# A gated cross-attention block with its feed-forward on one core: the first pair's normalisation ended on VectorE, a newly written order of steps, and the last half store from another queue

## The chip, the core and the metric

The kernel runs on 1 core of one Trainium2 chip. A core has TensorE (PE in the profile), which multiplies matrices, VectorE (DVE), ScalarE (ACT) and GpSimd (POOL), which work element by element, and SyncE (SP), which here only starts transfers. Each engine works through its own instructions in the order in which they are written and waits at semaphores for the others. The metric is the device time of one execution in microseconds (us), as a median over runs.

## What is computed

The inputs are `x` and `ctx` (16 batches x 64 tokens x 512), two scalar gates and three f16 weight matrices. Cut to what matters:

```python
x = x + tanh(g_xattn) * autocorrelation(layernorm(x), ctx, ctx)
x = x + tanh(g_ffn) * ffn(layernorm(x))

# autocorrelation(Q, K, V), for each channel:
corr = ifft(fft(Q) * conj(fft(K))).real      # over the 64 tokens
w, idx = top_k(corr, 8);  w = softmax(w)
out = sum_i w_i * V[min(idx_i + position, 63)]
# ffn(x): (silu(x @ W_gate.T) * (x @ W_up.T)) @ W_down.T,  hidden width 1792
```

## The kernel before

The 16 batches are handled as 8 **pairs** of 2 x 64 = 128 tokens (p = 0 to 7), and each pair goes through the same chain of steps. The Fourier transforms are matrix products with constant tables. For pair p the steps are, with a second number for the part where a step has several:

- `stats1`, `rstd1`, `q_norm`: mean and variance (DVE, lines 759 and 761); three small POOL instructions, which add epsilon (L578), take the power -1/2 (L580) and make the shift -mean*rstd (L583); then x*rstd + shift on ACT (L642).
- `kspec`, `qspec` on PE give the spectra (L928 for the first three pairs in f32, L920 after that in f16 with high and low parts), `kcopy` and `vcopy` on ACT take them out of PSUM, `prod` on DVE multiplies them (L782), `lags` on PE turns them back (L993, L1001, L1014 to L1016).
- `max`, `sub`, `match`, `sub8`, `mask`, `total` on DVE and `exp`, `exp8` on ACT make the weights of the eight best lags. `kspec` of the next pair takes the PSUM bank that `lags` filled, so it waits for `match` and `sub`.
- The weights are scaled (`scale`), transposed (`wt` on PE and `w_hi` on ACT for the first pair; `w_rows_hi`, `w_rows_lo` and the DMA `w_t` for the others), transformed (`wspec`, L1031 and L920), multiplied (`mix_prod`, DVE), split in f16 parts (`m_hi`, `m_lo`) and turned back (`mix`, L1048, L1056, L1071). `residual` adds them to x and takes the second statistics.
- `rstd2`, `xn`: the second normalisation, again three POOL instructions and one of ACT (L642). The result is transposed: `xt` on PE (L1079) for the first pair, the DMA `x_t` for the others. The first pair does all this in two halves of 64 tokens.
- The feed-forward has four parts: `gate` and `up` on PE (L937), `tanh` (ACT), `silu` and `hid` (DVE, L898 and L906), `h_hi` (ACT), `h_lo` (POOL), then `down` on PE (L1121), `out` on DVE (L911) and `store` (L567). A `gate` of part 2 or 3 writes the PSUM bank that `hid` of the part two before it reads, and so waits for that `hid`. The last pair's `out` and `store` go in two column halves, both stored from SP's queue.

What sets the order is one written list, ORDER (lines 173 to 230). Each engine's program walks the list and emits the steps that belong to it, so the list fixes the sequence on every engine. `warm` is a filler of matrix products on zeros that runs while PE has nothing to do. ON_VECTOR names the steps that go to DVE where two engines could take them.

## Time and profile before

| | us |
|---|---|
| median of 3 runs | 213.95 |
| lowest and highest run | 213.7, 213.95 |
| span of the profiled execution (first to last instruction) | 212.1 |
| PE busy within the span | 203.6 |
| DVE, ACT, POOL busy | 135.7, 131.4, 122.4 |

The page gives the profiled execution's span; the device time of the runs is 1.85 us above it, which lies outside the first and the last instruction. PE's granted clock is 9 tenths or more in every slice, and 1.00 in every stretch that was asked for, which is the higher of its two levels (1.2 and 2.4 GHz). "Busy" counts an instruction from its start to its modelled end, so one that overlaps its successor is not counted twice. A wait is shown with what ended it.

### The profile page before, as it was taken

To read this page: it belongs to the slowest core of one execution; us is meant where nothing else is said; L and a number is where in the kernel's file an instruction comes from. 1 tells how busy PE (TensorE), PEld (TensorE's weight loads), DVE (VectorE), ACT (ScalarE), POOL (GpSimd) and SP (SyncE) were. 2 spreads that over 40 slices of the span, in tenths; PEclk is the share of its full clock that TensorE was granted. 3 is DMA by queue.
4 is the path that set the end of the run, shared out by engine and by line. 5 is a ranking of instruction groups with operands and counts; after the bars stand their busy time and mean duration, and the time that the engine had idled before them with its cause. 6 is when DMAs were issued, how large, how long until landed. Compare 5 with 4: busy or idle time off the path is not lost.

```text
span 212.1 us, 6601 instructions
## 1 busy us (share of the span) xinstructions
PE 203.6 (96%) x2700; PEld 147.8 (70%) x2700; DVE 135.7 (64%) x408; ACT 131.4 (62%) x207; POOL 122.4 (58%) x151
## 2 busy tenths in 40 slices
PE   7889799999999999999999999999999999999993
PEld 2344369855398866795689665896598669859992
DVE  2499978977987884689478933898454426412411
ACT  2581776789897989697947894986335713502220
POOL 1200658588598977589848596797724734610430
PEclk9999999999999999999999999999999999999999
DMA  6999986420222201002011211120213300211001
GB/s 154 338 416 434 389 297 137 106 44 12 49 35 47 25 3 38 14 3 51 0 28 30 49 28 25 53 53 2 71 31 66 134 3 0 77 25 53 5 0 51
DMA packets 20734, 17.89 MB, mean 84 GB/s; under 512 B 16096, under 2 KB 16992, under 8 KB 20320
## 3 DMA queue, kind: packets, MB, share of 16 engines
q1 hardware_dynamic: 20704, 17.47, 27.5%
q8 instruction: 21, 0.34, 0.7%
q14 instruction: 9, 0.07, 0.1%
HBM read 10.65 MB, written 2.10 MB: 60 GB/s over the span
## 4 chain that ended last, share of the span: by engine, by line
PE 89%; DVE 5%; ACT 1%; DMA 1%; issue 1%; POOL 1%; DVEq 0%; POOLq 0%
PE psum L937 48%; PE psum L1121 23%; PE psum L920 6%; PE psum L1071 3%; PE psum L928 2%; PE psum L1056 2%; DMA x_sb<-x 1%; PE psum L1048 1%; PE psum L1014 1%; DVE top L792 1%; DVE probs L814 1%; DVE raw_stats L759 1%; PE psum L1016 1%; PE psum L1015 1%; DVE prod L782 1%
## 5 line engine op out<-in xcount | busy, mean ns | idle before, releaser
L937 PE MATMUL psum<-xt_hi,wu 128*128 128x128 f16 (+1 forms) x504 | 54.0, 213 | 0.0
L937 PE MATMUL psum<-xt_lo,wu 128*128 128x128 f16 (+1 forms) x504 | 54.0, 213 | 0.0
L937 PE MATMUL psum<-xt_hi,wg 128*128 128x128 f16 (+1 forms) x504 | 54.0, 213 | 0.0
L937 PE MATMUL psum<-xt_lo,wg 128*128 128x128 f16 (+1 forms) x504 | 53.9, 213 | 0.0
L632 POOL TENSOR_TENSOR hid_lo<-hid,hid_hi 128x512 f16<-128x512 f32 (+2 forms) x32 | 33.6, 1055 | 28.8 <-ACT hid_hi L750 28.7
L937 PEld LDWEIGHTS psum<-xt_hi,wg 128*128 128x128 f16 x504 | 44.8, 98 | 5.6 <-issue 5.0
L937 PEld LDWEIGHTS psum<-xt_hi,wu 128*128 128x128 f16 x504 | 45.0, 98 | 3.2 <-issue 2.4
L937 PEld LDWEIGHTS psum<-xt_lo,wu 128*128 128x128 f16 x504 | 45.1, 98 | 0.7
L937 PEld LDWEIGHTS psum<-xt_lo,wg 128*128 128x128 f16 x504 | 45.0, 98 | 0.6
L1121 PE MATMUL psum<-wd,hid_hi 128*128 128x512 f16 (+1 forms) x126 | 43.3, 356 | 0.0
L1121 PE MATMUL psum<-wd,hid_lo 128*128 128x512 f16 (+1 forms) x126 | 43.3, 355 | 0.0
L743 ACT ACTIVATE act<-psum 128x512 f32<-128x512 f32 (+2 forms) x32 | 17.2, 538 | 27.7 <-PE psum L937 27.7
L898 DVE SCALAR_TENSOR_TENSOR act<-act,psum 128x512 f32<-128x512 f32 (+2 forms) x32 | 19.7, 614 | 15.6 <-ACT act L743 15.5
L618 POOL TENSOR_TENSOR mixed_lo<-mixed,mixed_hi 128x512 f16<-128x512 f32 x20 | 23.0, 1161 | 3.2 <-ACT mixed_hi L721 3.1
L906 DVE TENSOR_TENSOR hid<-act,psum 128x512 f32<-128x512 f32 (+2 forms) x32 | 19.8, 619 | 6.9 <-PE psum L937 4.9
L911 DVE SCALAR_TENSOR_TENSOR x_sb<-psum,scales,x_sb 128x512 f32<-128x512 f32 (+1 forms) x9 | 6.1, 688 | 27.7 <-PE psum L1121 27.7
L750 ACT ACTIVATE hid_hi<-hid 128x512 f16<-128x512 f32 (+2 forms) x32 | 18.1, 569 | 7.8 <-DVE hid L906 7.7
L693 ACT ACTIVATE v_turned<-v_spec 32x1024 f32<-32x1024 f32 x20 | 21.1, 1055 | 0.5
L578 POOL TENSOR_SCALAR var_eps<-mean_var 128x1 f32<-128x1 f32 (+1 forms) x17 | 4.2, 244 | 27.4 <-DVE mean_var L761 26.6
L1121 PEld LDWEIGHTS psum<-wd,hid_hi 128*128 128x128 f16 x126 | 12.3, 98 | 10.9 <-issue 0.8
L1121 PEld LDWEIGHTS psum<-wd,hid_lo 128*128 128x128 f16 x126 | 12.3, 98 | 9.6
L602 POOL TENSOR_TENSOR prod_lo<-prod,prod_hi 128x512 f16<-128x512 f32 x12 | 13.8, 1160 | 8.1 <-ACT prod_hi L699 8.0
(95 smaller groups left out, 340.9 us busy)
## 6 DMA issues: line engine op xcount, KB each, us to landing
wg<-w_gate SPq DMA_DIRECT2D x1, 1792.0 KB, 8.9
wu<-w_up SPq DMA_DIRECT2D x1, 1792.0 KB, 12.8
wd<-w_down SPq DMA_DIRECT2D x1, 1792.0 KB, 16.9
out<-x_sb SPq DMA_DIRECT2D x7, 256.0 KB, 2.3
x_sb<-x SPq DMA_DIRECT2D x4, 256.0 KB, 4.8
ctx_sb<-ctx SPq DMA_DIRECT2D x4, 256.0 KB, 4.8
ctx_sb<-ctx SPq DMA_DIRECT2D x1, 1024.0 KB, 18.6
x_sb<-x SPq DMA_DIRECT2D x1, 1024.0 KB, 20.6
```

Source lines behind the costliest of these rows:

```text
L602: nc.gpsimd.tensor_tensor(prod_lo[:, e, n, :], prod[:, n, :], prod_hi[:, e, n, :], ALU.subtract).then_inc(split_sems["p_lo", False], 1)
L618: nc.gpsimd.tensor_tensor(mixed_lo[:, e, n, :], mixed[:, n, :], mixed_hi[:, e, n, :], ALU.subtract).then_inc(split_sems["m_lo", False], 1)
L632: nc.gpsimd.tensor_tensor(hid_lo[:, e, first:end, tok], hid32[:, n % 2, 0:ffn_cols(p, n)].rearrange("p (a t) -> p a t", a=end - first), hi ...
L693: nc.scalar.activation(v_turned[to:to + 32, e, :, :], v_spec[first:first + 32, e, :, :], ACT.Copy).then_inc(v_turns, 1)
L743: nc.scalar.activation(act32[:, n % 2, 0:cols], psum[:, gate_bank(p, n), 0:cols], ACT.Tanh, scale=0.5).then_inc(tanh_done, 1)
L750: nc.scalar.activation(hid_hi[:, e, first:end, tok], hid32[:, n % 2, 0:ffn_cols(p, n)].rearrange("p (a t) -> p a t", a=end - first), ACT.C ...
L898: nc.vector.scalar_tensor_tensor(a, a, 1.0, psum[:, gate_bank(p, n), 0:cols], ALU.add, ALU.mult).then_inc(silu_done, 1)
L906: nc.vector.tensor_tensor(hid32[:, n % 2, 0:cols], act32[:, n % 2, 0:cols], psum[:, up_bank(p, n), 0:cols], ALU.mult).then_inc(hid_done, 1)
L920: last = nc.tensor.matmul(psum[:, banks[b], :], consts[rows(b), forward(name, part)], data[rows(b), :], start=data is high and part == 0, ...
L937: last = nc.tensor.matmul(psum[:, bank, a * n:(a + 1) * n], w[:, k, m * P:(m + 1) * P], xt[:, e, k, tok], start=(k == 0 and part == 0), st ...
L1071: last = nc.tensor.matmul(psum[rows(b), mix_bank(p, b), :], mix_matrix(m, part), data[:, e, 2 * m + b, :], start=(n + m + part == 0), stop ...
L1121: last = nc.tensor.matmul(down_psum(p, h), hid[:, e, m, :], wd[:, m, cols], start=(m == 0 and part == 0), stop=(m == MT - 1 and part == 1))
```

## The change

1. For pair 0, `q_norm` and both parts of `xn` are one DVE instruction, (x - mean)*rstd (TENSOR_SCALAR with two per-row operands). POOL's shift for them goes, and so does ACT's instruction. New semaphores (`first_eps`, `first_rstd`, `first_normed`) carry this; the count of the other pairs' waits is shifted by it (`others`).
2. ORDER is another list. It moves steps of all pairs on all five queues.
3. The second column half of the last pair is stored from ACT's queue, with a semaphore of its own.
4. `w_whole` (pair 0's transposed weights) takes the place of one half of `v_turned`; the transposed normalised tokens `xt_hi`, `xt_lo` have four buffers in place of two; `h_hi` waits for the parts of `down` and no longer for the whole. Helpers for groups of pairs (GROUPS, `group_of`, `first_step`, `ffn_steps`) are written in, with groups of one pair, so that their counts equal the earlier ones.

```diff
-STEPS = 4
+GROUPS = tuple((p,) for p in range(PAIRS))
...
-ON_VECTOR = (("scale", 0, 0), ("scale", 0, 1),)
+ON_VECTOR = (("scale", 0, 0), ("scale", 0, 1), ("q_norm", 0, 0), ("xn", 0, 0), ("xn", 0, 1))
...
-    w_whole = sb("w_whole", [P, 2, D])
+    w_whole = v_turned[:, 0, :, :]
...
-    xt_hi = sb("xt_hi", [P, 2, KT, P], f16)
-    xt_lo = sb("xt_lo", [P, 2, KT, P], f16)
+    xt_hi = sb("xt_hi", [P, 4, KT, P], f16)
+    xt_lo = sb("xt_lo", [P, 4, KT, P], f16)
...
                 if step == "turn" and p in MOVED:
                     sp.wait_ge(v_copied, copies(p))
+                    if p == 2:
+                        sp.wait_ge(w_spectra, nth("wspec", 0, 1))
...
                 if step == "store":
-                    for h, cols in enumerate(halves(p)):
-                        sp.wait_ge(out_ready, p + h + 1)
-                        sp.dma_start(outv[:, p:p + 1, cols], x_sb[:, p:p + 1, cols]).then_inc(stored, 16)
-            sp.wait_ge(stored, 16 * (PAIRS + 1))
+                    cols = halves(p)[0]
+                    sp.wait_ge(out_ready, p + 1)
+                    sp.dma_start(outv[:, p:p + 1, cols], x_sb[:, p:p + 1, cols]).then_inc(stored, 16)
+            sp.wait_ge(stored, 16 * PAIRS)
+            sp.wait_ge(half_stored, 16)
...
+            def inverse_deviation(source, n, tok, stats_done, count, eps_done, done):
+                pool.wait_ge(stats_done, count)
+                nc.gpsimd.tensor_scalar_add(var_eps[tok, n:n + 1], mean_var[tok, source, 1:2],
+                                            EPS).then_inc(eps_done, 1)
+                pool.wait_ge(eps_done, count)
+                nc.gpsimd.tensor_tensor(rstd[tok, n:n + 1], var_eps[tok, n:n + 1], minus_half[tok, :],
+                                        ALU.pow).then_inc(done, 1)
...
-                if step == "rstd1":
-                    normalisers(e, e, slice(0, P), stats1, eps1, rstd1, shift1, p + 1)
+                if step == "rstd1" and p == 0:
+                    inverse_deviation(e, e, slice(0, P), stats1, 1, first_eps[0], first_rstd[0])
+                if step == "rstd1" and p > 0:
+                    normalisers(e, e, slice(0, P), stats1, p + 1, eps1, rstd1, shift1, p)
...
                 if step == "h_hi":
...
                     if p >= 2:
-                        act.wait_ge(down_done, p - 1)
...
+                        act.wait_ge(down_step, hidden_free(p, n))
+                    nc.scalar.activation(hidden(hid_hi, p, n), hidden32(p, n), ACT.Copy).then_inc(hid_high, 1)
+                if step == "store_half":
+                    act.wait_ge(out_ready, PAIRS + 1)
+                    nc.scalar.dma_start(outv[:, p:p + 1, halves(p)[1]], x_sb[:, p:p + 1, halves(p)[1]])\
+                      .then_inc(half_stored, 16)
...
+            def normalise(to, p, tok, source, n, rstd_done, count, done):
+                dve.wait_ge(rstd_done, count)
+                nc.vector.tensor_scalar(to, x_sb[tok, p, :], mean_var[tok, source, 0:1], rstd[tok, n:n + 1],
+                                        ALU.subtract, ALU.mult).then_inc(done, 1)
...
+                if step == "q_norm" and mine:
+                    normalise(normed[:, e, :], p, slice(0, P), e, e, first_rstd[0], p + 1, first_normed[0])
+                if step == "xn" and mine:
+                    normalise(xn[rows(n), :], p, rows(n), 2 + e, shift2_col(p, n), first_rstd[1], n + 1, first_normed[1])
...
                     if p == 0:
                         pe.wait_ge(whole_first, 16)
-                        pe.wait_ge(normed1, 1)
+                        pe.wait_ge(first_normed[0], 1)
```

Three places show how the new list moves instructions. The names in the rows are the tiles that an instruction writes and reads; the line numbers of the second fence of each place are those of the changed file.

The first place is DVE at pair 0's second half and pair 1's products, from `match:0.1` on (MATCH_REPLACE). Before:

```order
L814 MATCH_REPLACE probs<-top,psum 128x64 x4
L818 TENSOR_REDUCE total<-expo 128x4
L821 RECIPROCAL inv_total<-total 128x4
L869 TENSOR_SCALAR scales<-gates_tanh 128x1
L870 TENSOR_SCALAR scales<-gates_tanh 128x1
L797 TENSOR_TENSOR expo<-psum,top 128x4x64
L846 SCALAR_TENSOR_TENSOR mixed<-psum,k_spec 128x512
L846 SCALAR_TENSOR_TENSOR mixed<-psum,v_spec 128x512
L782 TENSOR_TENSOR prod<-psum,k_spec 128x512
L826 SCALAR_TENSOR_TENSOR expo<-probs,expo 128x4x64
L782 TENSOR_TENSOR prod<-psum,k_spec 128x512
L879 SCALAR_TENSOR_TENSOR x_sb<-psum,scales,x_sb 64x512
```

And now, from the same step on:

```order
L904 MATCH_REPLACE probs<-top,psum 128x64 x4
L908 TENSOR_REDUCE total<-expo 128x4
L911 RECIPROCAL inv_total<-total 128x4
L916 SCALAR_TENSOR_TENSOR expo<-probs,expo 128x4x64
L959 TENSOR_SCALAR scales<-gates_tanh 128x1
L960 TENSOR_SCALAR scales<-gates_tanh 128x1
L840 BN_STATS raw_stats<-x_sb 128x6
L842 BN_AGGR mean_var<-raw_stats 128x2
L936 SCALAR_TENSOR_TENSOR mixed<-psum,k_spec 128x512
L936 SCALAR_TENSOR_TENSOR mixed<-psum,v_spec 128x512
L872 TENSOR_TENSOR prod<-psum,k_spec 128x512 x2
L922 TENSOR_TENSOR probs<-expo,inv_total 128x4x128
```

The mask of the second half (`expo<-probs,expo`) has left its place between the two products of pair 1, its `sub` has gone ahead of `match:0.1`, and the statistics of pair 2 (BN_STATS) have come behind the mask from ahead of `match:0.1`.

The second place is PE around pair 2's first transform (`psum<-ctx_sb,consts`), which waits for pair 1's `match`. Before:

```order
L1023 MATMUL psum<-ident,probs 128x128 x4
L1031 MATMUL psum<-w_whole,consts 128x512 x2
L1079 MATMUL psum<-ident,xn 128x64 x4
L928 MATMUL psum<-ctx_sb,consts 128x512 x2
L1048 MATMUL psum<-mixed,consts 64x512 x2
```

And now:

```order
L1119 MATMUL psum<-ident,probs 128x128 x4
L1127 MATMUL psum<-v_turned,consts 128x512 x2
L1019 MATMUL psum<-ctx_sb,consts 128x512 x2
L1175 MATMUL psum<-ident,xn 128x64 x4
L1144 MATMUL psum<-mixed,consts 64x512 x2
```

The transposes of the normalised tokens (`xt:0`, `psum<-ident,xn`) have moved from ahead of that transform to behind it.

The third place is PE at pair 3's query transform (`qspec:3`, `psum<-q_hi,consts` and `q_lo`) before:

```order
L1056 MATMUL psum<-mixed,consts 64x512 x2
L920 MATMUL psum<-q_hi,consts 128x512 x2
L920 MATMUL psum<-q_lo,consts 128x512 x2
L920 MATMUL psum<-q_hi,consts 128x512 x2
L1056 MATMUL psum<-mixed,consts 64x512 x2
```

And now:

```order
L1011 MATMUL psum<-q_hi,consts 128x512 x2
L1011 MATMUL psum<-q_lo,consts 128x512 x2
L1011 MATMUL psum<-q_hi,consts 128x512 x2
L1011 MATMUL psum<-w_hi,consts 128x512 x2
L1011 MATMUL psum<-w_lo,consts 128x512 x2
L1011 MATMUL psum<-w_hi,consts 128x512 x2
```

`qspec:3` stood between the two parts of `mix:1`; now it stands directly ahead of `wspec:2`. Such neighbours were three before (`wspec:1` and `kspec:3`, `qspec:4` and `wspec:3`, `wspec:5` and `kspec:7`) among the 17 f16 transforms, and are six now (`wspec:1` and `kspec:3`, `qspec:3` and `wspec:2`, `qspec:4` and `wspec:3`, `qspec:5` and `wspec:4`, `wspec:5` and `qspec:6`, `wspec:6` and `qspec:7`).

## Rows read from the trace of the kernel before

**Rows 1.** The page: busy time and share of each engine; PE in 40 slices.

```profile
PE 203.6 (96%) x2700; PEld 147.8 (70%) x2700; DVE 135.7 (64%) x408; ACT 131.4 (62%) x207; POOL 122.4 (58%) x151
PE   7889799999999999999999999999999999999993
```

**Rows 2.** PE's waits: engine, line, whom it waited for, us in total, times, longest.

```profile
PE psum L1031 <- ACT w_whole L711: 1.4, 2, 0.7
PE psum L950 <- DVE hid_lo L756: 1.2, 1, 1.2
PE psum L928 <- ACT normed L642: 0.8, 1, 0.8
```

**Rows 3.** A stretch: length, busy PE, PEld, DVE, ACT, POOL, clock, DMA share, GB/s.

```profile
28.10:208.70 180.60, 180.41 (x2599) 137.31 (x2598) 115.19 (x322) 116.22 (x182) 116.17 (x133) 1.00 0.18 43
```

**Rows 4.** The chain that ended last, near its start: start, us, what.

```profile
4.99 0.58 POOL rstd L580
...
5.66 0.28 POOL shift L583
5.96 0.82 ACT normed L642
...
6.91 1.99 PE psum L928 x8
```

**Rows 5.** Timeline of DVE, 3 to 26 us: start, duration, line, operation, tiles.

```profile
3.58 0.69 DVE L759 BATCH_NORM_STATS2 raw_stats<-x_sb 128x6 f32<-128x512 f32 x1 [2.46 <-DMA x_sb<-x]
...
18.51 0.42 DVE L826 SCALAR_TENSOR_TENSOR expo<-probs,expo 128x256 f32<-128x256 f32 x1
18.84 0.68 DVE L782 TENSOR_TENSOR prod<-psum,k_spec 128x512 f32<-128x512 f32 x1
...
21.62 1.15 DVE L792 MAX8 top<-psum 128x8 f32<-128x64 f32 x8
22.80 0.69 DVE L797 TENSOR_TENSOR expo<-psum,top 128x512 f32<-128x512 f32 x1
23.41 0.08 DVE L814 MATCH_VALUE_LOAD probs<-top,psum 128x8 f32 x1
...
25.00 0.68 DVE L846 SCALAR_TENSOR_TENSOR mixed<-psum,k_spec 128x512 f32<-128x512 f32 x1
```

**Rows 6.** Timeline of PE, 24 to 26 us.

```profile
24.07 0.40 PE L1079 MATMUL psum<-ident,xn 64*128 64x64 f32 x4
25.14 1.13 PE L928 MATMUL psum<-ctx_sb,consts 64*128 64x512 f32 x4 [0.67 <-DVE probs L814]
```

**Rows 7.** The chain again, from 65 us on.

```profile
65.87 1.40 PE psum L920 x12
...
76.89 0.75 PE psum L920 x6
77.64 1.89 PE psum L937 x32
...
82.12 1.79 PE psum L937 x32
```

**Rows 8.** Timeline of DVE from 208 us: the two halves of the last `out`.

```profile
208.24 0.92 DVE L911 SCALAR_TENSOR_TENSOR x_sb<-psum,scales,x_sb 128x256 f32<-128x256 f32 x2 [4.88 <-PE psum L1121]
```

**Rows 9.** Timeline of SP's queue from 208 us: the two half stores.

```profile
208.75 0.33 SPq L567 DMA_DIRECT2D out<-x_sb  x1
...
209.52 0.33 SPq L567 DMA_DIRECT2D out<-x_sb  x1
```

**Rows 10.** All stores (line 567): us from issue to landing.

```profile
DMA to landing us min/median/max: 1.7/2.3/2.5
```

**Rows 11.** DMA issues of the first microsecond: KB, us to landing.

```profile
x_sb<-x SPq DMA_DIRECT2D x1, 256.0 KB, 2.8
```

**Rows 12.** Line 826 by form: ns min/median/max, first and last start.

```profile
L826 DVE SCALAR_TENSOR_TENSOR probs<-probs,expo x7: 681/692/1658, 27.0 to 146.8; 128x512 f32<-128x512 f32 x7
```

**Rows 13.** Groups by form: busy us, mean ns, idle before.

```profile
L906 DVE TENSOR_TENSOR hid<-act,psum 128x512 f32<-128x512 f32 x23 | 15.8, 687 | 6.4 <-PE psum L937 4.9 <-issue 0.7 <-DVE act L898 0.5
```

294 lines of the change are left out of this document (170 added, 124 removed).

## The prediction

> **What bounds the kernel now.** I read the page first. PE is busy for 203.6 us of a span of 212.1 [rows 1], and its slices are full but for the first seven and the last one. Between 28.1 and 208.7 us it is busy for 180.41 of 180.60 us at the full granted clock, while DVE, ACT and POOL are each busy for about 115 [rows 3]. So time can be won in three places only: PE's waits before 28 us, the 3.4 us after its last product, and what PE itself spends in between beyond the products. The list of waits names the first: 1.4 us in two waits for the transposed weights (L711), 0.8 for the first normalisation and 1.2 for the very first memset [rows 2]; with 0.67 for `match` of pair 1 [rows 6] these are most of the idle time of the head.
>
> **The first normalisation.** The reciprocal deviation is ready at 4.99 + 0.58 = 5.57 us. Then come POOL's shift, ACT's 0.82 us and a handover of 0.13, and PE starts `qspec:0` at 6.91 [rows 4], 1.34 after 5.57. Now one DVE instruction stands there. Its kind (one tensor from SBUF, 512 elements a row) is not in the trace. The nearest row is the statistics over the same tile, 0.69 us [rows 5]; the lower bound is 0.42, what DVE takes for half the elements [rows 5]. I take 0.69, with 0.05 before it and 0.14 after it as at ACT's place: 0.88 us, `qspec:0` at 6.45, **0.46 earlier** (0.73 with 0.42). PE is free for it by then: it waited 0.8 us for this instruction before [rows 2], so since about 6.1.
>
> The rows show no one-source DVE operation of that size, and the 0.69 is that of other operations. The Trainium skill, page "VectorE: DVE Perf Modes", section "Mode 2×_2P — use both read ports for one tensor", says that an f32 operation on one SBUF tensor with scalars runs two elements a cycle; by it the duration is near the lower bound, and the predicted time would be 0.27 lower.
>
> **Does it reach the end of the head?** From there to the first `gate` (at 28.1 us before) the path goes through DVE: `prod:0`, the weights of the first half, `wt`, `w_hi`, `wspec`, `mix_prod`, the products of pair 1, `lags:1`, then `max`, `sub`, `match` of pair 1, and `kspec:2`. I replayed this with the durations of the rows. ACT now does `exp:0` ahead of both `kcopy:1`, so the weights come earlier still; the second filler of PE (`warm`) starts earlier with the lags it follows and holds up `wt:0` by 0.1 at most; the two waits of 0.7 for `w_hi` stay. The new order adds one gain: the mask of the second half no longer stands between the two products of pair 1, which takes 18.84 - 18.51 = 0.33 us out ahead of `lags:1` [rows 5]. `max`, `sub` and `match` follow unchanged (1.18 + 0.61 + 1.59 by their starts [rows 5]). So `kspec:2` starts 0.46 + 0.33 = 0.79 earlier, 24.35 against 25.14 [rows 6].
>
> Then the order gives a part back. `xt:0` (0.40 us) ran inside the wait for `match` before, at 24.07 [rows 6]; now it stands behind `kspec:2`, on the path. DVE's new `xn:0` comes in time for that place: it is issued behind `match`, at about 24.3, and PE asks at 25.4. **The head: 0.46 + 0.33 - 0.40 = 0.39 us** (0.66 with the short instruction).
>
> **PE between 28 and 208 us.** The products are the same, but their neighbours are not. One f16 transform of six products alone takes 0.75 us; two side by side take 1.40, not 1.50 [rows 7], which is 0.10 for each neighbour won. Coming back from a transform, the first 32 products of `gate` or `up` take 1.89 us, elsewhere 1.79 [rows 7]: 0.10 for each return. By the two lists the 17 transforms stand in 14 blocks before and in 11 now, 3 x 0.10 = 0.30; the returns from a transform or `mix` to the feed-forward are 17 before and 15 now, 0.20. **Together 0.50.** Both sizes are small and each rests on a difference of rows, so I bound the term from 0 to 0.6. The other moves of `gate`, `up` and `down` cost nothing as long as their covers last.
>
> **The covers.** From the products between a step that feeds the other engines and the step that needs the result, I compared what PE has to do in between. Most covers are a microsecond or more above what DVE, ACT and POOL need by the rows. Tight ones are: `lags:5` to `kspec:6`, 4.44 us, against max 1.18, match 1.59, sub 0.69, with `silu:3` now between them (0.69 at most) and handovers, 4.3; `out:2` ahead of `gate:3.1`, level within 0.1; `xn:0.1` ahead of `xt:0.1`, 0.3 to 1. For these I take off **0.25 us**, an estimate: about 0.1 at each. A loss from 0 to 1 is possible.
>
> **The tail.** The two halves of `out` take DVE from 208.24 to 209.16 [rows 8]. The first store is issued 0.03 after its half is done, at 208.75; the second only at 209.52, 0.36 after its half [rows 9], because SP still has the first in hand. From ACT's queue, which is idle, it can go at 209.20: **0.32 earlier**. The transfer itself (1.7 to 2.5 us [rows 10]) stays. Nothing in this trace was ever issued from ACT. The first transfer of SP's queue landed after 2.8 us [rows 11], 0.5 above a store's median, so the bound on the other side is a loss of 0.2.
>
> **Nothing for the rest.** `w_whole` in `v_turned`, four token buffers and finer waits of `h_hi` change no wait that PE has: the buffers they guard have been free for a pair's length. The new wait of `turn:2` for `wspec:0.1` on SP's queue stands ahead of `w_t:2`, but it ends near 23 us and `turn:2` is issued past 34. `gates:0` and `q_norm:1` now stand ahead of `exp:0` on ACT; `q_norm:1` waits for POOL's shift until about 10.5, so `exp:0` ends near 11.7, and DVE comes to its mask at about 11.8: no cost, with 0.1 in hand.
>
> **Sum.** 0.39 + 0.50 + 0.32 - 0.25 = 0.96 us off the span of 212.1, so 211.1, and with the 1.85 us that lie outside, off the median 213.95: **213.0**.
>
> **Rivals.**
> - *Only the head holds.* The differences of rows 7 are an effect of the modelled ends and return nothing, and ACT's queue is as slow as SP's. Then 0.39 - 0.25 = 0.14 remains: 213.8, no change that can be told. For it speaks that PE shows 99.9% busy in that stretch; against it, that starts and not ends give the 0.10.
> - *DVE comes late to `hid`* (slower). In the new list `gate` waits for a `hid` with only one `up` part, 1.79 us, between them at four places (`gate:3.3`, `gate:4.3`, `gate:5.3`, `gate:7.2`); before, no such cover was under 3.58. `hid` takes 0.69 [rows 13] and handovers 0.12, so PE waits from the point at which DVE is more than 0.98 behind. One block of `match` too much in front of it (1.59) costs 0.6 at each place, 2.4 in all: 213.95 - 1.21 + 2.4 = 215.1. Against it: by my replay DVE waits for PE at these places, and it is busy for 64% of the span.
> - *DVE and POOL get in each other's way at the new instructions.* Line 826, which takes 0.69 us, took 1.66 once [rows 12]. If `xn:0.1`, which ends a wait for POOL just as POOL goes on to the scaling of pair 1, loses the same 0.97, it ends at about 32.2 and `xt:0.1` is late by 0.2 or less; `q_norm:0` and `xn:0` find POOL idle. Time 213.2. The Trainium skill, page "SBUF — State Buffer", section "SBUF: two separate sides", gives the rule for it: the two engines share a pair of ports which one instruction holds to its end. By that rule, the trace agrees in its one long row, and the loss stays inside my range.
>
> **How the numbers follow.** My forecast, a gain of 0.5 to 1.5 us, has 0.64, the third rival inside it. More than 1.5, with the short instruction and no cover lost (0.66 + 0.50 + 0.32 = 1.48 at the edge), has 0.06. Only the head, between 213.5 and 214.35, has 0.17. The late `hid` has 0.13; from its price downwards, one place late would only eat the gain. A measurement of this kernel tells a change from about 0.2%, 0.43 us. So faster 0.70, same 0.17, slower 0.13. The range goes from 212.3 (the short instruction, and all bounds at their better ends: 213.95 - 1.6) to 214.1, inside the second case; about 0.2 is left out.
>
> **What would show it.** Right: the first `normed` product of PE near 6.3, `kspec:2` near 24.3 and the first `gate` near 27.6; the stretch from there to PE's last product shorter than 180.6 by some 0.25 to 0.5 with no new wait; the last half store issued 0.05 after its `out`. Wrong: waits of PE for DVE at `gate` (L937's new line) or for POOL at `lags`, a landing time from ACT's queue near 3 us, or a first `gate` at 28 in spite of an early `qspec:0`.

## The result: slower by 0.8%, with five new waits of PE

The changed kernel takes **215.43 us** (median of 6 runs, 215.01 to 216.51) against 213.95 (6 runs) and a forecast of 213.0: ratio 1.008, 95% interval 1.0053 to 1.0107. Two of its six executions had a granted clock of 0.992 over the span and took 216.5; the median of the others, with a clock of at least 0.996 ("at full clock" below), is 215.2. The profiled execution took 215.12, with a span of 213.3 against 212.1 before, so the rows below account for 1.2 us.

The page of the changed kernel, busy time and PE's slices (as [rows 1]):

```profile
PE 203.7 (95%) x2700; PEld 148.9 (70%) x2700; DVE 135.5 (64%) x411; ACT 128.4 (60%) x204; POOL 121.7 (57%) x148
PE   7989699999999999999999899999999999999993
```

PE does the same work, and slices 5 and 23 (counted from 1) have lost a digit, slice 2 has won one. The head is the smaller part. VectorE's normalisation and PE's start, in their timelines:

```profile
5.42 0.55 DVE L846 TENSOR_SCALAR normed<-x_sb,mean_var,rstd 128x512 f32<-128x512 f32 x1 [1.09 <-POOL rstd L662]
...
5.44 1.36 PE L1019 MATMUL psum<-ctx_sb,consts 64*128 64x512 f32 x4 [0.25 <-DMA ctx_sb<-ctx]
6.63 1.03 PE L1019 MATMUL psum<-normed,consts 64*128 64x512 f32 x4
```

`qspec:0` starts at 6.63 instead of 6.91, no longer held by its normalisation. `kspec:2` starts at 24.32 against 25.14 [rows 6], the first `gate` at 27.48 against 28.07. **The head has won 0.59 us.** Of this, 0.38 lies ahead of `prod:0` (7.70 against 8.08) and 0.21 behind it. The first part hangs on the landing of `ctx` too: the kernel before with nothing but its last store moved (e12) starts `prod:0` at 7.75, and the changed kernel in a second profile (e15) at 7.55, with the first `gate` at 27.70. From there to PE's last product, the view by stretches, and the list of PE's waits (columns as in [rows 2, 3]):

```profile
27.48:210.10 182.62, 180.35 (x2599) 138.24 (x2598) 113.89 (x323) 115.44 (x182) 117.68 (x133) 1.00 0.19 45
```

```profile
PE psum L1127 <- ACT v_turned L793: 1.4, 2, 0.7
PE psum L1019 <- DVE probs L904: 1.3, 1, 1.3
PE psum L1046 <- DVE hid_lo L837: 1.2, 1, 1.2
PE psum L1011 <- issue: 1.1, 2, 0.6
PE psum L1011 <- DMA w_lo<-w_lo_rows: 0.7, 1, 0.7
PE psum L1019 <- DMA ctx_sb<-ctx: 0.2, 1, 0.2
PE psum L1110 <- POOL prod_lo L683: 0.2, 1, 0.2
PE psum L1175 <- DVE xn L846: 0.2, 1, 0.2
```

PE is busy for 180.35 of 182.62 us; before it was 180.41 of 180.60 [rows 3]. The difference is five waits: `xt:0.1` (L1175) 0.17, `lags:2` (L1110) 0.20, `wspec:1` (L1011) 0.51 at 40.9, `kspec:6` (L1011) 0.63 at 107.1 and `wspec:5` (L1011, for the DMA) 0.74 at 118.2, together **2.25 us**. Behind the last half of `out`, which ends at 209.71 + 0.92 = 210.63, the span lasts 2.67 us against 2.94 (212.1 - 209.16). So -0.59 + 2.02 - 0.27 = 1.16, the span's difference within rounding.

**First chain, 30 to 41 us.** Timelines of POOL and DVE:

```profile
29.84 1.07 POOL L662 TENSOR_TENSOR rstd<-var_eps,minus_half 128x1 f32<-128x1 f32 x1
30.88 1.04 POOL L689 TENSOR_TENSOR probs<-probs,inv_total 128x512 f32<-128x512 f32 x1
```

```profile
29.79 0.69 DVE L916 SCALAR_TENSOR_TENSOR probs<-probs,expo 128x512 f32<-128x512 f32 x1 [0.34 <-ACT expo L784]
30.94 1.26 DVE L846 TENSOR_SCALAR xn<-x_sb,mean_var,rstd 64x512 f32<-64x512 f32 x1 [0.46 <-POOL rstd L662]
32.23 0.69 DVE L872 TENSOR_TENSOR prod<-psum,k_spec 128x512 f32<-128x512 f32 x1
```

POOL's power takes 1.07 us beside `mask:1` (0.57 elsewhere), then `xn:0.1` takes 1.26 beside POOL's scaling (`xn:0`: 0.53). They end 0.43 and 0.28 us behind the other engine's instruction. `prod:2` starts at 32.23 (31.21 before); `p_lo:2`, `lags:2`, `w_rows_lo:1` and its transfer, and `wspec:1` come after it. How much of the 0.51 at `wspec:1` belongs to this chain is open: its last transfer landed at 37.29 + 3.12 = 40.41, just as PE came free, and PE started 0.52 later for nothing that the profile shows. In e10 and e16 `xn:0.1` takes the same 1.26, and the wait at `wspec:1` is absent in the one and 0.13 in the other.

**Second chain, 102 to 107 us.** DVE, then POOL:

```profile
102.03 1.15 DVE L882 MAX8 top<-psum 128x8 f32<-128x64 f32 x8 [1.99 <-PE psum L1112]
103.22 0.95 DVE L892 TENSOR_TENSOR expo<-top 128x64 f32<-128x64 f32 x1
104.09 0.08 DVE L904 MATCH_VALUE_LOAD probs<-top,psum 128x8 f32 x1
...
105.68 0.68 DVE L987 SCALAR_TENSOR_TENSOR act<-act,psum 128x512 f32<-128x512 f32 x1
106.28 0.68 DVE L887 TENSOR_TENSOR expo<-psum,top 128x512 f32<-128x512 f32 x1
```

```profile
100.71 3.38 POOL L699 TENSOR_TENSOR mixed_lo<-mixed,mixed_hi 128x512 f16<-128x512 f32 x3
```

`sub8:5` (L892) has a median of 0.23 us. Here it takes 0.95 and ends 0.08 us behind the third of POOL's `m_lo:4` (104.09). In the new list it stands between `max:5` and `match:5`, so `match` and `sub:5`, which `kspec:6` waits for, come 0.73 late.

**Third chain, 108 to 118 us.** SP's queue:

```profile
112.57 1.19 SPq L623 DMA_TRANSPOSE w_hi<-w_hi_rows  x1
113.82 1.25 SPq L623 DMA_TRANSPOSE w_lo<-w_lo_rows  x1
```

`kcopy:6` stands ahead of `w_rows_hi:5` on ACT, so both transfers are issued late, and `w_t:5.1` lands 4.1 us after its issue; the other thirteen transposing transfers of weights take 2.4 to 3.5. `wspec:5`, which the new list brought forward, waits. After 2.5 us the transfer would have landed at 116.3, and PE came free for `wspec:5` at 118.19 - 0.74 = 117.45: without the late landing this wait would not be there. It does not follow from the late `kspec:6` either, for it stays where that delay is gone (e3, e4).

### The profile page after: what moved, and what is told of

It reads as the page before. It is cut to its first block, busy times and chain, and to the rows that moved or that the text cites. A ratio compares the mean times of both kernels' runs of the same rounds, so it can differ in the third digit from the quotient of the medians.

```text
span 213.3 us, 6596 instructions
## 1 busy us (share of the span) xinstructions
PE 203.7 (95%) x2700; PEld 148.9 (70%) x2700; DVE 135.5 (64%) x411; ACT 128.4 (60%) x204; POOL 121.7 (57%) x148
## 3 DMA queue, kind: packets, MB, share of 16 engines
q1 hardware_dynamic: 20560, 17.34, 27.6%
## 4 chain that ended last, share of the span: by engine, by line
PE 78%; DVE 9%; DMA 4%; issue 3%; ACT 3%; POOL 2%; SPq 0%; DVEq 0%; ACTq 0%
PE psum L1033 41%; PE psum L1221 23%; PE psum L1011 6%; PE psum L1167 3%; DMA w_lo<-w_lo_rows 2%; PE psum L1152 2%; DMA ctx_sb<-ctx 2%; PE psum L1019 2%; DVE raw_stats L840 2%; DVE probs L904 2%; DVE prod L872 1%; DVE top L882 1%; ACT k_spec L768 1%; PE psum L1110 1%; DVE x_sb L969 1%
## 5 line engine op out<-in xcount | busy, mean ns | idle before, releaser
L1033 PE MATMUL psum<-xt_hi,wg 128*128 128x128 f16 (+1 forms) x504 | 53.5, 213 | 0.0
L1033 PE MATMUL psum<-xt_lo,wg 128*128 128x128 f16 (+1 forms) x504 | 53.4, 213 | 0.0
L1033 PE MATMUL psum<-xt_hi,wu 128*128 128x128 f16 (+1 forms) x504 | 53.4, 213 | 0.0
L1033 PE MATMUL psum<-xt_lo,wu 128*128 128x128 f16 (+1 forms) x504 | 53.3, 213 | 0.0
L1033 PEld LDWEIGHTS psum<-xt_hi,wg 128*128 128x128 f16 x504 | 44.8, 98 | 4.4 <-issue 3.6
L1033 PEld LDWEIGHTS psum<-xt_hi,wu 128*128 128x128 f16 x504 | 44.9, 98 | 3.1 <-issue 2.1
L1033 PEld LDWEIGHTS psum<-xt_lo,wg 128*128 128x128 f16 x504 | 45.0, 98 | 0.4
L1033 PEld LDWEIGHTS psum<-xt_lo,wu 128*128 128x128 f16 x504 | 45.0, 98 | 0.1
L714 POOL TENSOR_TENSOR hid_lo<-hid,hid_hi 128x512 f16<-128x512 f32 (+2 forms) x32 | 33.1, 1040 | 19.2 <-ACT hid_hi L829 19.2
L768 ACT ACTIVATE k_spec<-psum 64x1024 f32<-64x1024 f32 x14 | 14.2, 1014 | 1.6 <-PE psum L1011 1.4
```

What stands on the lines that cost most here:

```text
L714: nc.gpsimd.tensor_tensor(hidden(hid_lo, p, n), hidden32(p, n), hidden(hid_hi, p, n), ALU.subtract).then_inc(hid_low, 1)
L768: nc.scalar.activation(k_spec[rows(n), e, :, :], psum[0:L, k_bank(p, 0):k_bank(p, 1) + 1, :], ACT.Copy, scale=SPEC).then_inc(k_copied, 1)
L1033: last = nc.tensor.matmul(o, w[:, k, m * P:(m + 1) * P], moving, start=(k == 0 and part == 0), stop=(k == KT - 1 and part == 1))
```

## The experiments

Theory: the waits come from VectorE and GpSimd holding each other up, in places where the new list left no cover. Rivals: the new instructions themselves cost the time; the list's covers (what PE has to do between a step that feeds the other engines and the step that needs the result) are too short whoever does what; the clock.

| kernel | median, us (runs) | ratio to before, 95% interval | median at full clock |
|---|---|---|---|
| e1_old_list | 213.19 (12) | 0.9944 (0.9921 to 0.9968) | 213.18 |
| e2_new_list | 214.84 (12) | 1.0036 (1.0004 to 1.0068) | 214.76 |
| e3_sub8_later | 216.17 (12) | 1.0047 (1.0004 to 1.0090) | 214.96 |
| e4_no_low_part | 215.51 (12) | 1.0049 (1.0018 to 1.0081) | 214.66 |
| e5_rows_first | 215.26 (12) | 1.0042 (1.0010 to 1.0074) | 214.78 |
| e6_mask_later | 215.03 (12) | 1.0032 (0.9995 to 1.0069) | 214.67 |
| e7_xt_back | 215.73 (12) | 1.0048 (1.0013 to 1.0084) | 214.86 |
| e8_all | 213.73 (12) | 0.9989 (0.9953 to 1.0026) | 213.57 |
| e9_old_mask | 213.39 (12) | 0.9971 (0.9953 to 0.9988) | 212.86 |
| e10_filler | 215.81 (6) | 1.0094 (1.0064 to 1.0125) | 215.81 |
| e12_store_alone | 214.00 (11) | 1.0012 (0.9998 to 1.0026) | 213.91 |
| e13_stats_later | 214.89 (12) | 1.0055 (1.0028 to 1.0082) | 214.89 |
| e14_spliced | 214.50 (12) | 1.0027 (1.0001 to 1.0053) | 214.41 |
| e15_after_again | 215.38 (12) | 1.0057 (1.0022 to 1.0092) | 215.36 |
| e16_filler_again | 215.05 (12) | 1.0051 (1.0022 to 1.0079) | 215.05 |

The kernel before ran in the same rounds each time; its median at full clock was 214.06 with e1 to e4, 214.05 with e5 to e8, 213.83 with e9 to e13 and 213.94 with e14 to e16. Between kernels of different rounds a difference of 0.2 us tells nothing.

**e1: the changed code with the old list.**

```diff
-ON_VECTOR = (("scale", 0, 0), ("scale", 0, 1), ("q_norm", 0, 0), ("xn", 0, 0), ("xn", 0, 1))
+ON_VECTOR = (("scale", 0, 0), ("scale", 0, 1), ("q_norm", 0, 0))
-ORDER = the new list
+ORDER = the list of before, and store_half:7 at its end
```

> The changed kernel with the list of steps of before: pair 0's first normalisation stays one VectorE instruction, its second normalisation goes back to ScalarE (with GpSimd's shift), the last half store stays on ScalarE's queue. Theory (the new list costs the time, through five waits of PE that sum to 2.25 us): here those waits are absent. The head keeps 0.28 us (first query transform at 6.63 instead of 6.91; without the new list the mask still stands between the two products of pair 1), the tail keeps 0.27: 213.95 - 0.55 = 213.4 us, between 213.1 and 213.7. Rival (the VectorE instruction and ScalarE's store are themselves the loss): 214.5 or more.

213.19 us, below both kernels: neither VectorE's `q_norm:0` nor ScalarE's store is the loss (both parts of `xn` are back on ScalarE here). Its stretch behind the first `gate`:

```profile
27.46:208.00 180.54, 180.42 (x2599) 137.42 (x2598) 114.95 (x321) 116.26 (x182) 116.34 (x133) 1.00 0.19 47
```

0.12 us of waits there, against 0.19 before the change.

**e2: the old code with the new list.** The diff is ORDER alone, without `store_half:7`.

> The kernel before with the new list alone: both normalisations of pair 0 by GpSimd's shift and ScalarE, both half stores from SyncE's queue. Theory (two of the three chains of waits come from the list alone, at the sixth key transform, 0.63 us, and the fifth weight transform, 0.74; the third comes from VectorE's second normalisation standing beside GpSimd's scaling): the first two stay, the third (0.88 us in three places) mostly goes. Head: 0.33 won by the mask, 0.40 lost by the transposes. 213.95 + 1.37 + 0.07 - 0.2 = 215.2 us, between 214.9 and 215.6. Rival (the new list's covers are too short everywhere, whoever normalises): all five waits stay and the head gains nothing, 216.0 or more.

214.84, a little under the forecast. Its trace has the waits at `kspec:6` (0.62) and `wspec:5` (0.61) and none at `xt:0.1`, `lags:2` or `wspec:1`; but this profiled execution has a stretch at the lower clock ahead of those three (its rows stand at e10 below). The small subtraction is as long as in the changed kernel:

```profile
104.74 0.95 DVE L799 TENSOR_TENSOR expo<-top 128x64 f32<-128x64 f32 x1
```

The list alone makes the second and the third chain. That the first needs VectorE's `xn:0.1` is shown by e8, at full clock: with `xn:0.1` on ScalarE neither `xt:0.1` nor `lags:2` waits.

**e3: `sub8:5` moved out of the gating chain.**

```diff
-max:5 m_lo:4.2 sub8:5 match:5 exp8:5
+max:5 m_lo:4.2 match:5
...
-sub:5 total:5 exp:5 kspec:6 hid:3
+sub:5 sub8:5 exp:5 exp8:5 kspec:6 hid:3 total:5
```

> The changed kernel with one small VectorE instruction moved: pair 5's eight subtractions (L892, 128x64, both inputs in SBUF) stand behind the large subtraction of the same pair and no longer between max and match; its exponential and the sums move with it. In the changed kernel this instruction took 0.95 us, beside GpSimd's subtraction of the low parts, against 0.2 elsewhere, ahead of the match that the sixth key transform waits for. Theory (it is held by GpSimd's instruction, and match, which reads PSUM, is not): match starts at 103.2, the wait of 0.63 before the sixth key transform goes, the one before the fifth weight transform (0.74) stays: 215.43 - 0.63 = 214.8 us. Rival (match or the large subtraction is held as long in its place, or the feed-forward's silu between them is the cause): the wait stays within 0.2, 215.3.

```profile
102.45 1.15 DVE L882 MAX8 top<-psum 128x8 f32<-128x64 f32 x8 [2.00 <-PE psum L1112]
103.63 0.09 DVE L904 MATCH_VALUE_LOAD probs<-top,psum 128x8 f32 x1
...
106.43 0.21 DVE L892 TENSOR_TENSOR expo<-top 128x64 f32<-128x64 f32 x1
```

`match` starts 0.03 behind `max` while POOL is still in `m_lo:4` (to 104.50): it reads PSUM, the memory into which PE writes its products, and is not held. The wait before `kspec:6` is gone, the one at `wspec:5` (0.73) stays, as the theory had it. The time at full clock fell by 0.2 (0.4 against e15), less than 0.63; the executions of this kernel scatter from 214.25 to 218.4, and the time alone would not decide.

**e4: the GpSimd instruction changed, VectorE's left alone.**

```diff
+                    if p == 4 and n == 2:
+                        nc.gpsimd.memset(mixed_lo[:, e, n, :], 0.0).then_inc(split_sems["m_lo", False], 1)
+                    else:
```

> The changed kernel, with its list, but for pair 4 the low part of the third product is set to zero by GpSimd instead of being computed: a write that reads no tile stands where the subtraction with two inputs from SBUF stood, beside VectorE's small subtraction of pair 5 (0.95 us in the changed kernel). Left out is that one low part. Theory (VectorE's instruction waits until GpSimd's, which reads SBUF, has ended): it takes 0.2 us here, the wait of PE before the sixth key transform (0.63) goes, 214.8 us. Rival 1 (VectorE is slow there for a reason of its own): it stays at 0.95 and the time at 215.4. Rival 2 (any instruction of GpSimd holds it, writes too): it ends with GpSimd's instruction, and the wait shrinks only by what that one is shorter.

DVE, then POOL:

```profile
103.39 0.23 DVE L895 TENSOR_TENSOR expo<-top 128x64 f32<-128x64 f32 x1
```

```profile
103.09 0.53 POOL L700 MEMSET mixed_lo<- 128x512 f16 x1
```

Both run between 103.39 and 103.62, and VectorE's takes its usual 0.23. No wait is left before `kspec:6`; 214.66 at full clock, 0.5 below the changed kernel. The first rival falls: the 0.95 was a wait for the GpSimd instruction beside it, which read SBUF, the memory of all other tiles. Against the second rival (a write holds it too) the test is thin: the memset ends just where VectorE's instruction ends unheld, while a held one ended 0.08 behind its holder in the changed kernel, and the shorter memset would have ended PE's wait either way.

**e5: pair 5's weights earlier.**

```diff
-kcopy:6.1 rstd1:7 gate:3.2 tanh:3.1 w_rows_hi:5 silu:3.1 w_t:5 up:3.1 w_rows_lo:5
+w_rows_hi:5 kcopy:6.1 gate:3.2 tanh:3.1 silu:3.1 w_t:5 up:3.1 w_rows_lo:5 rstd1:7
```

> The changed kernel with pair 5's weights handed on earlier: ScalarE makes w_rows_hi:5 between the two parts of kcopy:6 (before, it came behind both and tanh:3.1), and GpSimd makes w_rows_lo:5 ahead of pair 7's deviation. Theory (the fifth weight transform waits because both stand late in their queues and their transposing transfer then lands 4.1 us after its issue): the low part is issued near 112.3 instead of 113.82, lands by 116.5, and the wait of 0.74 us before that transform goes; the wait of 0.63 before the sixth key transform stays: 214.7 us. Rival (the transfers are what is slow there, whenever they are issued, or one collides with another): the landing grows by what the issue gains, and 0.5 or more of the wait stays, 215.3.

The wait at `wspec:5` is gone, 214.78 at full clock. The forecast was half right: the low part is issued 5.09 us behind the start of `kspec:6` (6.76 before the edit), and it also lands 2.5 us after that and not 4.1. The rows of DMA activity show why it may be (last section). This profiled execution has a stretch at the lower clock from 24.4 to 27.8 us; the waits at `xt:0.1` and `wspec:1`, which the edit does not touch, are absent in it.

**e6: the mask behind `xn:0.1`.**

```diff
-mask:1 q_norm:3 gate:0.1 xn:0.1 scale:1
+q_norm:3 gate:0.1 xn:0.1 mask:1 scale:1
```

> The changed kernel with two VectorE instructions exchanged: pair 1's mask (L916, two inputs from SBUF) stands behind xn:0.1 instead of ahead of it, so GpSimd's scaling of pair 1, which needs the mask, also starts behind xn:0.1. Theory (GpSimd's power instruction took 1.07 us beside that mask instead of 0.57, and xn:0.1 took 1.26 beside that scaling instead of 0.53; each waits for the other engine's instruction to end): both are short again, xn:0.1 ends near 31.0 and prod:2 near 32.4 instead of 32.9; the waits at xt:0.1 (0.17) and lags:2 (0.20) go and the one at the first-pair weight transform (0.51) falls below 0.3: 214.6 to 214.9 us. Rival (these instructions are slow at that place whatever stands beside them, or ahead of it the landing of the transfer sets the last wait): durations and waits stay, 215.3.

POOL, then DVE:

```profile
33.23 0.57 POOL L662 TENSOR_TENSOR rstd<-var_eps,minus_half 128x1 f32<-128x1 f32 x1
```

```profile
33.84 0.55 DVE L846 TENSOR_SCALAR xn<-x_sb,mean_var,rstd 64x512 f32<-64x512 f32 x1 [0.99 <-POOL rstd L662]
34.42 0.69 DVE L916 SCALAR_TENSOR_TENSOR probs<-probs,expo 128x512 f32<-128x512 f32 x1
```

Both instructions have their short durations, and the three waits of the first chain are absent; those at `kspec:6` (0.64) and `wspec:5` (0.76) stay. 214.67 at full clock, as forecast. This profiled execution had a stretch at the lower clock ahead of it, so its starts are some 3 us later. In e5, which has such a stretch and not this edit, the waits at `xt:0.1` and `wspec:1` are absent too, so what is read here is the durations, the missing wait at `lags:2` (0.20 in e5) and the time.

**e7: `xt:0` back ahead of `kspec:2`.**

```diff
-ON_VECTOR = (("scale", 0, 0), ("scale", 0, 1), ("q_norm", 0, 0), ("xn", 0, 0), ("xn", 0, 1))
+ON_VECTOR = (("scale", 0, 0), ("scale", 0, 1), ("q_norm", 0, 0), ("xn", 0, 1))
...
-sub:1 wspec:0.1 match:1 q_norm:2 sub8:1 xn:0 kspec:2 exp8:1 k_hi:3 mix_prod:0.1 mix_prod:0.3 xt:0
+xn:0 sub:1 wspec:0.1 match:1 q_norm:2 sub8:1 xt:0 kspec:2 exp8:1 k_hi:3 mix_prod:0.1 mix_prod:0.3
```

> The changed kernel with xt:0 back ahead of kspec:2, inside the wait for pair 1's match, and to have it in time there xn:0 back on ScalarE; xn:0.1 stays on VectorE, all else stays. The wait ahead of kspec:2 is 1.3 us in one piece in the changed kernel, and two of its six executions (216.5 us) had a granted clock of 0.992 over the span, against 1.00 in the others; in an execution of the new list that showed 0.992, the clock between 24 and 28 us was 0.71. Theory: the 0.40 us of xt:0 come off the path, and the clock stays at its higher level there in nearly all executions, because PE no longer idles so long: 214.8 us in the undisturbed ones, and hardly any at 216.5. Rival (the lower clock has nothing to do with this wait): 0.4 won, the share of executions near 216 unchanged.

`xn:0` takes GpSimd's shift and ScalarE again. On the clock a miss: 4 of 12 executions still at 0.992. The wait ahead of `kspec:2` only fell from 1.30 to 0.83. In its profile `xn:0.1`, still on VectorE, takes 1.26 us again beside the scaling. The time came down by 0.3 to 214.86 at full clock.

**e8: all repairs together.** The edits of e3, e5 and e7, and `("xn", 0, 1)` out of ON_VECTOR too.

> All repairs at once on the changed kernel: xt:0 ahead of kspec:2, both parts of pair 0's second normalisation on ScalarE, pair 5's small subtraction behind the large one, its weights handed on earlier; q_norm:0 on VectorE, the last half store on ScalarE's queue and the rest of the new list stay. Theory (the five waits of PE, 2.25 us, and the moved transposes, 0.40, are all that is wrong with the new list): 215.2 - 2.25 - 0.40 = 212.55 us, between 212.2 and 213.1. Rival (repaired waits come back at the next step with a short cover): above 213.5.

```profile
27.68:208.58 180.90, 180.22 (x2599) 138.21 (x2598) 111.65 (x320) 116.28 (x183) 117.63 (x133) 1.00 0.20 46
```

The stretch is 1.72 us shorter than the changed kernel's, and of the five waits only 0.16 at `wspec:1` is left. A new one of 0.44, for nothing that the profile shows, stands at `gate:0.1`. 213.57 at full clock: 1.6 of 2.25 + 0.40 is back, and the forecast of 212.55 missed by a microsecond; by its number the rival (above 213.5) holds, though what came back in the trace is only that 0.44. Counted from `prod:0` to the first `gate`, the head is 19.64 us here, 19.78 in the changed kernel, 19.99 before: `xt:0` gave 0.14 and not 0.40 (0.23 in e14, which has the same head).

**e9 and e13: moves on VectorE in the head of e1's list.**

```diff
-prod:1 mix:0.1 mask:0.1 prod:1.1
+prod:1 mix:0.1 prod:1.1 mask:0.1
```

> The old list with q_norm:0 on VectorE and the last half store on ScalarE's queue (e1_old_list, 213.19 us), and in it one instruction moved: the mask of pair 0's second half stands behind prod:1.1 instead of between the two products of pair 1. Theory (the 0.33 us that the mask takes there lie on the path to match of pair 1 and the first gate, as the prediction had it for the new list): 212.85 us, the wait ahead of kspec:2 falls from 0.41 to about 0.1. Rival (the gain is used up behind it, at the scaling or the transposed weights): 213.2.

```diff
-scale:0 sub8:0.1 wt:0 stats1:2 exp8:0.1 w_hi:0 match:0.1
+scale:0 sub8:0.1 wt:0 exp8:0.1 w_hi:0 match:0.1
...
-match:1 k_lo:3 q_norm:2 xt:0
+match:1 stats1:2 rstd1:2 k_lo:3 xt:0
...
-x_hi:0
+x_hi:0 q_norm:2
```

> e9_old_mask with three more moves: pair 2's first statistics (stats1:2, 0.68 + 0.18 us on VectorE) go from ahead of pair 0's second match to behind pair 1's match, its deviation on GpSimd and its normalisation on ScalarE follow them (rstd1:2, q_norm:2 behind x_hi:0). VectorE is busy without a gap from 13.5 us to the match of pair 1 in every list so far. Theory (it is the path of the head there): the first gate comes another 0.6 to 0.8 us earlier, 212.1 to 212.3 us. Rival (another chain, the transposed tokens or the transposed weights, then sets the first gate): 0.2 or less below e9_old_mask.

Both missed. In e9 `max:1` starts 13.55 us behind `prod:0`, as in e1: the mask has moved past `prod:1.1`, but it still stands ahead of `max:1` on the same engine. The 213.39 (212.86 at full clock) are not to be told from e1: that the 212.86 meets the forecast of 212.85 is luck, for the kernel before, too, was 0.23 faster in these rounds than in those of e1. In e13 VectorE, relieved of the statistics, waits ahead of the first `mix_prod` instead:

```profile
16.23 0.69 DVE L945 SCALAR_TENSOR_TENSOR mixed<-psum,k_spec 128x512 f32<-128x512 f32 x1 [0.56 <-PE psum L1136]
```

The path of the head goes through `w_hi:0` and `wspec:0` there, and the statistics had filled a gap. Put behind `match:1` they cost: `mix:0.2` waits 0.26, `qspec:2` 0.60 and `wspec:1` 0.75.

**e10, e15, e16: does PE's idle time ahead of `kspec:2` lower the clock?**

```diff
-WARM_UP = ((9, 4), (9, 7))
+WARM_UP = ((9, 4), (9, 7), (4, 6))
...
-xn:0 kspec:2
+xn:0 warm:0.2 kspec:2
```

> The changed kernel with four products on zeros put into PE's wait of 1.3 us ahead of kspec:2, into a PSUM bank that is free there; nothing else moves. By the runs so far, the granted clock of the span is 0.992 or less, with a stretch near 25 us at the lower level, in about a third of the executions of kernels in which this wait is 1.3 us, in a quarter where it is 0.83, and in few where it is 0.67 or 0.41. Theory (the idle of PE at that place lets the clock fall): with the wait at about 0.45 such executions become rare, 0 to 2 of 12; the others stay at 215.2 us, and the median comes to 215.2. Rival (what the head waits for elsewhere, the late landing of ctx above all, sets the clock): 3 to 6 of 12 as before, median 215.4 to 215.7.

> The changed kernel again, as the measure for the filler on the same chip in the same rounds. Both theories: 215.2 us in the executions at full clock, and 3 to 6 of 12 with a clock of 0.992 or less, 1 to 1.5 us longer.

> The changed kernel with the four products on zeros in the wait ahead of kspec:2, as in e10_filler. Theory (PE's idle there lets the clock fall): 0 or 1 of 12 executions with a clock of 0.992 or less, the rest as the changed kernel at full clock, 215.2 us. Rival (what sets the clock lies elsewhere): 3 or more of 12.

With the filler 0 of 18 executions (e10 and e16) were at 0.992 or below; the changed kernel itself had 2 of 12 in the rounds of e16 (e15, where 3 to 6 were forecast) and 4 of 18 in all, which alone would not decide. Over all kernels with the wait of 1.3 us in one piece (the changed kernel, e2 to e6, e15) it was 26 of 78, with 0.83 (e7, e8, e14) 11 of 36, and in the kernel before and e12, with 0.67 [rows 6], 8 of 139. What such an execution looks like, by stretches of e2 (columns as in [rows 3]):

```profile
24.00:25.00 1.00, 0.09 (x2) 0.00 (x0) 1.00 (x11) 0.44 (x1) 0.43 (x2) 1.00 1.01 430
25.00:26.00 1.00, 0.61 (x2) 0.30 (x4) 1.00 (x6) 1.00 (x3) 0.00 (x0) 0.83 0.85 320
26.00:27.00 1.00, 1.00 (x4) 0.22 (x1) 0.66 (x2) 0.74 (x3) 0.00 (x0) 0.50 1.00 371
27.00:28.00 1.00, 1.00 (x7) 0.72 (x5) 0.00 (x0) 0.32 (x2) 0.00 (x0) 0.50 1.09 393
28.00:29.00 1.00, 1.00 (x2) 0.23 (x1) 0.91 (x2) 1.00 (x3) 0.00 (x0) 0.50 1.02 381
29.00:30.00 1.00, 1.00 (x3) 0.14 (x1) 0.61 (x4) 0.98 (x2) 0.49 (x2) 0.96 1.06 391
```

PE is idle from 24.1 to 25.4, then the clock is at 0.50 (its lower level, 1.2 GHz) for about 3.4 us in which PE has work. By the 0 of 18 against 26 of 78 this wait is a cause of the executions at the lower clock. It is not the loss itself: at full clock the filler leaves the time about where it was (215.05 against 215.36; e10 came to 215.81, with 1.53 us of wait for `w_lo` at `wspec:2` in its profile, which no other kernel showed). The old list has such executions too when its idle time is put together otherwise (3 of 12 in e9, 4 of 12 in e13), so the wait ahead of `kspec:2` is not the only place. Nor is the lower clock all that makes an execution long: at a clock of 0.999 or more, e16 has executions of 216.49 and 216.81 and e3 one of 218.38, and what makes those long is open.

**e12: the store alone, in the kernel before.**

```diff
-                    for h, cols in enumerate(halves(p)):
-                        sp.wait_ge(out_ready, p + h + 1)
-                        sp.dma_start(outv[:, p:p + 1, cols], x_sb[:, p:p + 1, cols]).then_inc(stored, 16)
+                    cols = halves(p)[0]
...
+                if step == "store_half":
+                    act.wait_ge(out_ready, PAIRS + 1)
+                    nc.scalar.dma_start(outv[:, p:p + 1, halves(p)[1]], x_sb[:, p:p + 1, halves(p)[1]])\
+                      .then_inc(half_stored, 16)
```

> The kernel before with one edit: the last half store is issued from ScalarE's queue. Theory: 0.27 to 0.32 us earlier from its half of out, span 3.2 us behind PE's last product instead of 3.47: 213.95 - 0.3 = 213.65 us. Rival (the two transfers share the same engines, and the landing is as late as before): no change, and e1_old_list's gain of 0.8 comes from the normalisation.

No gain: 214.00, and the interval leaves at most 0.04 us. The trace shows the earlier issue all the same:

```profile
209.14 0.37 ACTq L755 DMA_DIRECT2D out<-x_sb  x1
```

That is 0.03 behind its half of `out`. In this execution the transfer landed 2.4 us later, and the span behind `out` is 2.97 us, as long as before; in the fourteen other profiles with this store the landing was 1.8. Whether such landings are why the median shows nothing is open, and so is which part of the changed code gives e1 its 0.9 us (213.19 against 214.07 in the same rounds): its trace has 0.3 at the end and 0.61 at the first `gate` (27.46), nearly all of it ahead of `prod:0` (7.48 against 8.08), where the landing of `ctx` has its part.

**e14: the new list's head, the old list's body.** The new list up to `gate:0` with the edit of e7 and ScalarE's `xn`, then the steps that are left in the old order.

> The new list of steps up to the first gate (with xt:0 back ahead of kspec:2 and pair 0's second normalisation on ScalarE), and behind it the old list; q_norm:0 on VectorE, the last half store on ScalarE's queue. Theory (the new list's head is worth 0.2 to 0.35 us, counted from the first product prod:0 to the first gate, and its body nothing): 213.19 - 0.3 = 212.9 us, between 212.6 and 213.3, no wait of PE behind the first gate. Rival (the body of the new list, mended, is better than the old one, and e8_all lost its time elsewhere): no better than 213.3.

214.41 at full clock. At the seam `lags:2` waits 0.76 for `p_lo:2`, which stands behind `w_rows_lo:1` on GpSimd in the old list; 0.32 more is at `up:0`. The question of the bodies is left to e8 and e1: 180.90 with 0.60 of waits in it against 180.54, so the mended body is at best 0.2 us better.

## Why the prediction was wrong, point by point

- **The first normalisation: right.** 0.55 us, between the bounds of 0.42 and 0.69. The Trainium skill, page "VectorE: DVE Perf Modes", section "Mode 2×_2P — use both read ports for one tensor", put it near the lower bound; the measured 0.55 lies in the middle. From the start of the statistics to the end of the normalisation it is 2.56 us (3.41 to 5.97) against 3.20 before (3.58 to 6.78), 0.64 less. The start of `qspec:0` moved by 0.28 and not 0.46, since it now stands behind `kspec:0`, which had to wait for `ctx` until 5.44 (5.00 before); in no profile with this instruction does `qspec:0` wait for it.
- **The head: right in the number, in part by luck.** `kspec:2` at 24.32 (forecast 24.35), the first `gate` at 27.48 (27.6), 0.59 against 0.39. But the working gave 0.33 to the mask, which has only moved to another place ahead of `max:1` on the same engine, and e9 shows that such a move gains nothing. Counted from `prod:0`, `kspec:2` came 0.44 earlier (16.62 against 17.06) mainly because two gaps of VectorE closed: about 0.2 ahead of the first `mix_prod`, and 0.20 for ACT's `exp:0`, whose new place the working named without a price. The second, in the timeline of before:

```profile
12.27 0.19 DVE L818 TENSOR_REDUCE total<-expo 128x4 f32<-128x32 f32 x1 [0.20 <-ACT expo L705]
```

  The transposes behind `kspec:2` cost 0.23 (3.16 us from there to `gate`, 2.93 before) and not the 0.40 taken off.
- **PE's neighbours: wrong, 0.50 for 0.06.** Busy time in the stretch is 180.35 against 180.41 [rows 3]. The differences of [rows 7] are of the order of the modelled ends and return almost nothing. The first rival said so.
- **The covers: this is the step that failed.** "For these I take off 0.25 us ... A loss from 0 to 1 is possible." It was 2.25. Of the three places named as tight two did wait (not `gate:3.1`), but they were summed with the durations that their instructions have alone. At `kspec:6` the sum of 4.3 against 4.44 left out `sub8:5`, which the new list put ahead of `match`: 0.2 alone, 0.95 beside `m_lo:4`. That is 0.63. At `wspec:5` the cover behind `lags:5` fell from 25.0 to 14.8 us (by the two traces, waits taken off), and the chain through ACT, POOL and two transfers was not summed at all; it would still have fitted, had the second transfer not landed 1.6 us late. That is 0.74.
- **The third rival: right in its mechanism, wrong in its reach.** "If `xn:0.1` ... loses the same 0.97, it ends at about 32.2 and `xt:0.1` is late by 0.2 or less": it lost 0.73, ended at 32.20, and `xt:0.1` was late by 0.17. But the working stopped there. What stood behind `xn:0.1` on VectorE was `prod:2`, and through it 0.20 at `lags:2` and perhaps part of the 0.51 at `wspec:1`. Nor is line 826 the "one long row" of the trace of before. There the same kind of small subtraction that made the second chain (`sub8`) takes 1.18 us beside POOL's subtraction of the low parts, just ahead of that row, at a place where PE does not wait for it (DVE, then POOL):

```profile
99.09 1.18 DVE L802 TENSOR_TENSOR expo<-top 128x64 f32<-128x64 f32 x1
100.20 1.66 DVE L826 SCALAR_TENSOR_TENSOR probs<-probs,expo 128x512 f32<-128x512 f32 x1
```

```profile
97.92 3.39 POOL L618 TENSOR_TENSOR mixed_lo<-mixed,mixed_hi 128x512 f16<-128x512 f32 x3
```

  So the price was on record, and no search was made for the same pairing in the new list. The Trainium skill, page "SBUF — State Buffer", section "SBUF: two separate sides", says that a VectorE instruction with two SBUF inputs contends only with GpSimd instructions that read SBUF, for a whole instruction. The runs agree: 0.95 beside a subtraction (e2), 0.23 beside a write (e4, with the small margin given there), and `match`, which reads PSUM, is free (e3).
- **The late `hid`: did not come.** PE has no wait at L1033.
- **The tail: right in the trace of the changed kernel, not by itself.** 0.27 of the forecast 0.32 in its span; alone, nothing in the trace or in the time (e12).
- **Not foreseen:** with the wait ahead of `kspec:2`, 1.3 us in one piece, a third of the executions fall to the lower clock for a while.

The sum with the measured sizes (the stretch is 2.02 us longer: 2.25 of new waits, less 0.06 of busy time and the small waits of before): 213.95 - 0.59 + 2.02 - 0.27 = 215.1, against 215.2 at full clock.

## What to carry to other kernels

Where an order is rewritten, pair every moved VectorE instruction that has its inputs in SBUF with what GpSimd runs at that moment, and sum the cover with the length of both; if the instruction gates nothing, move it behind what does. The trace of before has the price: an instruction that takes several times its own median beside one of the other engine, even where nothing waits for it. A late step is to be followed through the queue in which it stands, to the transfer and to the next engine, until some cover swallows it. A move on a busy engine gains only if it passes the instruction that the path waits for (e9), and a gap that looks like work may be filling a wait (e13).

## What the runs showed of the hardware that was not expected

- **A transfer's landing and a fetch of instructions.** In the nine profiles in which `w_t:5.1` was issued at its place in the new list, it landed after 3.95 to 4.26 us. DMA activity of the changed kernel from 114.22 to 118.22 us (40 slices: busy tenths, then GB/s):

```profile
DMA  9520000029999952060000000000000000000000
GB/s 220 125 27 0 0 0 0 0 59 200 233 218 212 210 136 32 10 167 0 0 0 0 0 0 0 0 0 0 0 0 0 0 0 0 0 0 0 0 0 0
q8 instruction: 1, 0.02, 1.5%
```

  The last packets with data start in slice 17 (115.9 us), and one packet of the instruction queue, 0.95 us long, follows at once (slice 18, 115.94). The transfer's last two packets, of 4 bytes, start only at 116.87 and 116.88, where that packet ends, and the landing is another microsecond later (117.94). In e5, by the same view from 113.75 to 117.75, the instruction packet comes 1.8 us after the transfer's last packet (115.50), and the landing was 2.5:

```profile
DMA  9620000028999972000000000000000000050000
GB/s 210 136 32 0 0 0 0 0 44 182 228 228 207 215 161 44 3 0 0 0 0 0 0 0 0 0 0 0 0 0 0 0 0 0 0 164 0 0 0 0
```

  In all nine the transfer's last two packets start within 0.2 us of the end of the instruction packet; in the eight others (the kernel before and e1 among them) they start 0.2 us or more before it does, and the landing was 2.4 to 2.5. The same holds for all 476 DMA transposes of the 17 profiles: of the 121 beside which a packet of the instruction queue ran between 1.1 and 2.15 us after the issue, 99 landed after more than 2.9 us, of the other 355 only 4. So a fetch of instructions holds up the end of a transfer here, by 0.9 us as far as the packets show; the other 0.7 us of this delay stay open, and no run moved a fetch by itself.
- **The lower clock lasts.** After 1.3 us of idle PE it stayed at 0.50 for about 3.4 us of work (e2), and in the kernels with that wait the median of such executions was 0.9 to 1.9 us above that at full clock. With four products on zeros in the wait it stayed up in 18 of 18; a gain in time from them is not shown (215.05 against 215.38 over all executions of e16 and e15, and 215.81 in e10).
